# Moving two PSUM evictions of the attention loop from ScalarE to VectorE

### What is the reference?

```
qg = q.reshape(B, T, KV, G, D)
scores = einsum('btkgd,bskd->bkgts', qg, k) * D**-0.5 + tril(ones((T, T)))
p = softmax(scores)
out = einsum('bkgts,bskd->btkgd', p, v).reshape(B, T, C)
x = x + (out @ wo.T + bo)
x = x + (gelu(layernorm(x) @ proj1.T + b1) @ proj2.T + b2)
```

### What does the change do?

The copy of `pvps` into the attention output (`emit_af`, once in four steps, 64 in all) and the copy of `wops` with the bias into `tmpw` (`emit_evac`, 64 in all) leave ScalarE's program and enter VectorE's. In a step they stand behind the scaling of `p_sb` and ahead of the residual add. The semaphores and the steps stay the same. After the last step VectorE does, for each unit, the weight cast, the copy of the unit before, and the residual add of the one before that.

```diff
-                def emit_evac(s, k):
+                def emit_evac(v, k):
                     i = k % NCC
-                    p.w(s, "s_pe", bC["s_pe"] + k + 1)
-                    p.w(s, "s_dve", bC["s_dve"] + max(k - 1, 0))
-                    p.inc(s.activation(tmpw[k % 2][:], wops[:], AF.Identity,
-                                       bias=bof[:, i:i + 1]), "s_act")
+                    p.w(v, "s_pe", bC["s_pe"] + k + 1)
+                    p.w(v, "s_dve", bC["s_dve"] + max(k - 1, 0))
+                    p.inc(v.tensor_scalar(out=tmpw[k % 2][:], in0=wops[:],
+                                          scalar1=bof[:, i:i + 1], scalar2=None,
+                                          op0=ALU.add), "s_act")
...
-                def emit_af(s, kvi):
+                def emit_af(v, kvi):
...
-                    p.inc(s.activation(dst, src, AF.Identity, bias=f32(0.0)),
-                          "s_act_af")
+                    p.inc(v.tensor_copy(dst, src), "s_act_af")
...
                 def phC_act(s):
...
-                        if u >= 7 and (u - 7) % G == 0 and (u - 7) // G < NKV:
-                            emit_af(s, (u - 7) // G)
-                        if u in act_at:
-                            emit_evac(s, act_at[u])
-                    for kvi in range(((NU - 8) // G) + 1, NKV):
-                        emit_af(s, kvi)
-                    for k in tail_units:
-                        emit_evac(s, k)
...
                 def phC_dve(v):
...
+                        if u >= 7 and (u - 7) % G == 0 and (u - 7) // G < NKV:
+                            emit_af(v, (u - 7) // G)
+                        if u in evac_at:
+                            emit_evac(v, evac_at[u])
                         if u in radd_at:
                             emit_radd(v, radd_at[u])
-                    for j, k in enumerate(tail_units):
+                    for kvi in range(((NU - 8) // G) + 1, NKV):
+                        emit_af(v, kvi)
+                    tl = tail_units
+                    for j, k in enumerate(tl):
                         emit_cast(v, k)
+                        if j >= 1:
+                            emit_evac(v, tl[j - 1])
                         if j >= 2:
-                            emit_radd(v, tail_units[j - 2])
-                    for k in tail_units[-2:]:
+                            emit_radd(v, tl[j - 2])
+                    if tl:
+                        emit_evac(v, tl[-1])
+                    for k in tl[-2:]:
                         emit_radd(v, k)
```

More of the change, by code:

```diff
@@ L461, in build_nc @@
                                   + 3 * (k % NCC))
-                pe_at, act_at, cast_at, radd_at = {}, {}, {}, {}
+                pe_at, evac_at, cast_at, radd_at = {}, {}, {}, {}
                 tail_units = []
@@ L467, in build_nc @@
                         pe_at[uk] = k
-                        act_at[uk + 1] = k
+                        evac_at[uk + 1] = k
                         cast_at[uk - 2] = k
@@ L605, in build_nc @@
                 block.tensor(phC_pe)
-                def emit_af(s, kvi):
+                def emit_af(v, kvi):
                     tt2, kv2 = divmod(kvi, KVH)
-                    p.w(s, "s_pe_pv", kvi + 1)
+                    p.w(v, "s_pe_pv", kvi + 1)
                     dst = attfm[:].rearrange("p (h t) -> p h t", t=T)[
```

### What does the profiler show before the change?

How to read it: one execution, slowest core, us unless ns; L and a number is a source line. 1 busy time by engine, 2 the same in 40 slices (tenths; PEclk the granted TensorE clock), 3 DMA queues, 4 the chain that set the end, 5 groups by cost and what they waited for, 6 DMA issues and landing times.

```text
span 3653.6 us, 53185 instructions; the slowest of 8 cores (3634.5 to 3653.6 us)
## 1 busy us (share of the span) xinstructions
PE 3171.7 (87%) x20240; PEld 1630.9 (45%) x20240; DVE 1488.2 (41%) x2509; ACT 1005.1 (28%) x1875; POOL 98.8 (3%) x178
## 2 busy tenths in 40 slices
PE   4299988888888888864599999999948999999999
PEld 1044436565565555631244444444413444444444
DVE  2512247777777777732323132231332221312223
ACT  3124456655655665522110100001021001010010
POOL 1000000000000000010000000000000000000000
PEclk8699999999999999987799999999979999999999
DMA  5112310034224234267355555556745566565666
GB/s 207 49 46 71 80 41 2 2 92 112 76 82 121 77 82 117 82 146 217 90 152 150 151 149 152 150 154 155 210 147 134 152 152 150 150 153 149 154 157 194
DMA packets 726875, 448.31 MB, mean 123 GB/s; under 512 B 9441, under 2 KB 706145, under 8 KB 724578
## 3 DMA queue, kind: packets, MB, share of 16 engines
q1 hardware_dynamic: 708546, 377.79, 40.2%
q0 software_dynamic: 18080, 67.12, 5.6%
HBM read 411.32 MB, written 33.55 MB: 122 GB/s over the span
## 4 chain that ended last, share of the span: by engine, by line
PE 75%; ACT 8%; DVE 7%; DMA 5%; issue 4%; DVEq 0%; ACTq 0%; SPq 0%; POOL 0%; POOLq 0%
PE psh L971 24%; PE pso L991 24%; PE psqk L384 8%; PE pvps L593 6%; ACT xn L634 5%; PE wops L530 5%; PE ps_t L579 3%; DVE xn L658 2%; PE sc L569 2%; DMA wstg<-woT 2%; PE psvt L333 2%; DMA xstg<-xT 2%; DMA xn<-r1T 1%; DVE wbf L546 1%; DVE t L848 1%
## 5 line engine op out<-in xcount | busy, mean ns | idle before, releaser
L971 PE MATMUL psh<-qbuf,p1bf 128*128 128x512 bf16 x4096 | 889.6, 380 | 76.6 <-DVE p1bf L914 76.6
L991 PE MATMUL pso<-qbuf,p2bf 128*128 128x512 bf16 x4096 | 885.3, 379 | 11.7 <-ACT qbuf L1007 11.7
L634 ACT ACTIVATE xn<-sc 128x896 bf16<-128x896 f32 (+7 forms) x736 | 554.1, 770 | 427.4 <-PE sc L569 397.4
L971 PEld LDWEIGHTS psh<-qbuf,p1bf 128*128 128x128 bf16 x4096 | 401.6, 98 | 563.7 <-issue 83.3
L991 PEld LDWEIGHTS pso<-qbuf,p2bf 128*128 128x128 bf16 x4096 | 400.2, 98 | 496.8 <-issue 15.4
L1007 ACT ACTIVATE qbuf<-psh,b1f 128x1024 bf16<-128x1024 f32 x128 | 142.6, 1114 | 1400.1 <-PE psh L971 1400.1
L914 DVE CAST p1bf<-p1stg 128x2048 bf16<-128x2048 f32 x128 | 156.9, 1227 | 692.1 <-PE psh L971 614.4
L948 DVE CAST p2bf<-p2stg 128x2048 bf16<-128x2048 f32 x128 | 157.1, 1227 | 620.2 <-PE pso L991 529.7
L658 DVE COPY xn<-ps_t 128x2048 bf16<-128x2048 bf16 x256 | 312.5, 1221 | 155.8 <-PE ps_t L579 155.4
L569 PE MATMUL sc<-kbuf,qbuf 128*128 128x512 bf16 x1024 | 288.0, 380 | 99.4 <-ACT xn L634 83.0
L579 PE MATMUL ps_t<-ident_s,xn 128*128 128x128 bf16 x4096 | 273.0, 220 | 62.1 <-DVE xn L658 60.6
(11 more groups left out here) (86 smaller groups left out, 1331.0 us busy)
## 6 DMA issues: line engine op xcount, KB each, us to landing
p1stg<-p1T SPq DMA_DIRECT2D x128, 1024.0 KB, 7.8
p2stg<-p2T SPq DMA_DIRECT2D x128, 1024.0 KB, 7.3
wstg<-woT SPq DMA_DIRECT2D x64, 1024.0 KB, 7.2
wstg<-wqT SPq DMA_DIRECT2D x16, 1024.0 KB, 6.1
xw<-xT POOLq DMA_DIRECT2D x64, 256.0 KB, 3.8
r1T<-r1bw POOLq DMA_DIRECT2D x64, 256.0 KB, 3.9
xstg<-xT SPq DMA_DIRECT2D x8, 1024.0 KB, 6.6
xstg<-xT POOLq DMA_DIRECT2D x8, 1024.0 KB, 6.4
```

Source lines behind the costliest of these rows:

```text
L634: last = s.activation(p_sb[u % 3]()[:, il:ih], sc[sh][:, il - h0:ih - h0], AF.Exp, bias=f32(bias), scale=f32(D ** -0.5), accum_out=acc)
L971: ins = t.matmul(psh[hc % 2][:, sl], p1bf[hc % 2][:, c * 128:(c + 1) * 128], xn2[:, c * TH + ns * SWT: c * TH + (ns + 1) * SWT], start=(c ...
L991: ins = t.matmul(pso2[i % 2][:, sl], p2bf[i % 2][:, hc * 128:(hc + 1) * 128], hblk[:, hc * TH + ns * SWT: hc * TH + (ns + 1) * SWT], start ...
```

### How long did it take before?

| what | before |
|---|---|
| median of 3 executions | 3688.32 us (3656.78 to 3727.87) |
| the profiled execution's own time | 3655.15 us |
| its span, slowest core | 3653.6 us |
| cores, shortest to longest span | 3634.5 to 3653.6 us |
| TensorE matmul, busy | 3171.7 us (87%) |
| VectorE, busy | 1488.2 us (41%) |
| ScalarE, busy | 1005.1 us (28%) |
| from 620 to 720 us: PE, VectorE, ScalarE busy | 83.01, 77.30, 65.91 of 100 us |
| from 1420 to 1520 us: PE, VectorE, ScalarE busy | 87.80, 70.95, 54.83 of 100 us |
| granted TensorE clock in these two stretches | 1.00 and 0.97 of full |

### What did the forecast say?

In stage C no engine alone was the limit: TensorE and VectorE take turns through single tiles. The terms 12 + 26 - 4 + 4 = 38 us over 3688 gave a forecast of 3720 us, range 3680 to 3765 us.

### What happened to the run time?

Run time went up by 2.2%.

The changed kernel takes 3741.38 us (median of 8 executions, 3730.94 to 4149.17) against 3673.66 us (10 executions) for the kernel before, measured together. The ratio is 1.0222, with a 95% interval of 1.0202 to 1.0242: slower by 2.2%. The profiled execution took 3736.76 us with a span of 3735.2 us, 81.6 us more than the 3653.6 us before.

A forecast was written before the change was run, and what follows sets the result against it.

The forecast's parts named there:

- the sum: Whole kernel: 12 + 26 - 4 + 4 = 38 us of loss, put on 3688 us.
- The first 68 steps: Start of stage C: TensorE's work per step is short, VectorE sets the pace; 17 copies, 12 us, fully paid.
- The interleaved part: Later steps of stage C: 95 copies are 66 us, partly hidden in VectorE's idle time; 40% paid, 26 us.
- ScalarE's relief: Stage C: evictions leaving ScalarE give back some 4 us of TensorE's wait for exp, mostly for exp itself.
- The units behind the last step: After the last step: where weights come late, the eviction now stands behind the cast; 4 us in all.
- The rival: Stage C: exp wait falls mostly with the evictions, VectorE's 125.5 us idle takes all copies; 3650 us, no own chance.

### Why was the prediction right about the direction and too small in the size?

The forecast was 3720 us, with 3680 to 3765 as the range; 3741 us came out. The range held it, but the loss of 38 us that the sum gave was 81.6 us in the two profiled executions, and the chance of 0.10 for a loss over 2% was too low. That 3720 us lies only 21 us from the result is luck in the base: the sum was put on 3688 us, the median of three executions from 3657 to 3728 us, of which the profiled one took 3655 us. On that one the sum gives 3693 us, 44 us short of the changed kernel's profiled 3737 us.

**The main cause.** The changed kernel is slower by 2.2% because the two evictions stand in VectorE's order right before the copy that frees the single tile `ps_t`, in the short steps in which TensorE already waits for that copy. This costs twice: the waits themselves, and TensorE's granted clock, which falls to the lower of its two levels (1.2 in place of 2.4 GHz) behind the longer waits. With the same two evictions on VectorE at the top of the step, where it waits for the transposes anyway, the kernel took 3667 to 3674 us, 1.0026 of the kernel before. With them left where the change puts them, and 240 redundant score matmuls in TensorE's waits, it took 3707 to 3710 us, 1.0123. So of the 2.2%, about 1.0% (0.0222 - 0.0123, give or take 0.3%; some 36 us) comes back with the full clock and about 1.2% (some 45 us) stays; in the loop of stage C the traces have 34.1 and 42.1 us. The kernel before was not at full clock throughout either: the blocks of transposes, products with V and units that took longer than at full clock have some 7 us of extra length in its loop, and some 36 us in that of the changed kernel, added up from TensorE's timelines. As an estimate from these sums, the change cost some 29 us of clock and 47 us of waits there.

**The first 68 steps, forecast as 17 copies and 12 us, fully paid: right.** They went from 233.7 to 246.0 us, 12.3 us, at full clock in both. The copies are 16 and not 17, 10.9 us at 684 ns; up to the last step there are 111 evictions in all and not 112.

**The interleaved part, 95 copies of 66 us with 40% paid, 26 us: right for the waits, wrong as the whole price.** From step 68 on, the three stretches of 46 steps with output projection units, the gaps between them and the last steps lost 63.9 us. With TensorE kept at full clock by the redundant matmuls they lost 30.2 us (634.3 against 616.4 us in the stretches, 213.6 against 201.3 in the rest). That is 44% of the copies' 67.9 us (48 of 744 ns and 47 of 684 ns), or some 55% if the 7 us of slowed matmuls are taken off the kernel before as well. The step that failed is that the price of a wait was taken to be its length. VectorE's idle time behind a long product took none of the copies in, because they came behind the copy and the scaling there, when the idle time was over: before the copies of `ps_t` it was 155.8 us in the whole loop before and 161.9 after. The 40% was an average, too, and not a price for each copy: with the 63 copies of `pvps` alone on VectorE the loop lost 47.4 us, more than the 43.1 us that they take.

**The clock was left out of the sum: the missing term.** The sum has waits only and takes the length of every matmul as a constant, without a reason given. After waits of 2.29 us and more the 16 transposes took up to 1.87 us in place of 1.05, the product with V up to 5.36 us in place of 3.74, and a unit up to 5.74 us in place of 3.62. By the Trainium skill ("TensorE: Matmul & The Clock Gate", section "What's actually happening") the clock's default is the low level and recent activity lifts it; the trace agrees, with a granted clock of 0.94 in the third stretch, where it was 0.98 before, and of 1.00 with the redundant matmuls.

**4 us given back by ScalarE's relief: wrong.** TensorE's wait for exp did fall (83.0 to 60.8 us in stage C), but no time was won by it. With adds as long as the evictions on VectorE and the evictions left on ScalarE, TensorE waited 80.4 us for exp and 103.6 us before the transposes; with the evictions moved it was 60.8 and 137.3 us. VectorE set the pace: from one block of transposes to the next it was 4.61 us in the one and 4.66 us in the other, so what TensorE no longer waited for exp it waited for VectorE.

That kernel with the adds, with more work in all, took 3711 to 3717 us, about 25 us less than the changed one. The relief may even have hurt, because it joined two waits of TensorE (0.56 and 1.71 us) into one of 2.33 us (with 0.25 us before it), behind which the matmuls ran slow at all 12 places of the kind (transposes, product, unit), and not at 8 of them; the slowed matmuls sum to 36 us in place of 28. Another 3 us are the adds, which are shorter than the copies of `wops`. The handing over of the tiles is not excluded as a part of these 25 us: 2.7 us of them lie in the first 68 steps (243.3 against 246.0 us), where the clock is full in the changed kernel, and no run separates them.

**The units behind the last step, 4 us, for an eviction that stands behind a late weight cast: right.** They lost 4.3 us. TensorE's waits for the eviction rose there from 10.0 to 39.4 us in all, and its waits for the cast itself fell from 25.6 to 2.3 us: in the main the same late weights, now put down to the eviction behind the cast.

**The rival, everything taken in by VectorE's idle time and 3650 us: wrong for this order of instructions.** At the top of the step the idle time did take nearly all of them in, but even there nothing was gained: with ScalarE relieved the loop was 8.7 us longer than before. At neither of the two places tried on VectorE did the evictions make the kernel faster; other places were not tried.

### What carries over to other kernels?

Before work moves to another engine, ask where in that engine's order it will stand and which tile's release comes next; idle time that lies ahead of that place can't pay for it. Try an eviction first where the engine waits for a later product of the same producer, not behind the work that the producer waits for. And price a longer wait of TensorE twice, as its length and as the matmuls that may run at the lower clock behind it: read the granted clock stretch by stretch, at steps that both kernels share.

### What did the runs show of the hardware?

TensorE's wait and what ran behind it can be compared at the same 12 places of the loop in each kernel, where a block of transposes, a product with V and a unit follow each other. Something behind the wait took longer than at full clock

- at 1 of 12 in the kernel before (waits of 1.11 to 1.42 us),
- at 6 of 12 with only the copy of `pvps` on VectorE (1.11 us, once 1.41),
- at 2 of 12 with both evictions at the top of the step (1.64 to 1.94 us),
- at 8 of 12 with the adds (1.71 us, once 2.37),
- at all 12 in the changed kernel (2.29 to 2.64 us),
- at none with redundant matmuls in the wait (0.57 to 0.94 us left).

So the longest waits lost the clock each time, but a wait's length alone doesn't decide: 1.11 us went with 1 of 12 and with 6 of 12. In the changed kernel the transposes themselves still took 1.05 to 1.10 us at three of the places, and only the product behind them slowed, to 5.36 us. That the cutting of a wait into pieces matters was not isolated.

TensorE did 240 matmuls more in its waits, and the kernel got about 30 us shorter. When these extra matmuls met no wait, one stretch of 46 steps got 8.5 us longer.
